# Value halves of the context turned ahead by VectorE, and a first score tile with both key halves in one matmul

## What was changed

GpSimd still splits a tile of the context once a head, but earlier in the head and with the tile's two 64-row parts exchanged. VectorE then turns each half in 32 by 32 blocks during self-attention, SyncE stores the turned block in DRAM, and for cross attention eight transfers a pair read it back straight into the value halves. The transposes of TensorE and the copies and subtractions of ScalarE and VectorE that made the values are gone; gamma is divided by the scale that the values now carry. Apart from this, the first score tile of an item multiplies the high query half with both key halves in one matmul of 256 columns, and VectorE adds the second half with the mask in an instruction of its own.

```diff
+    def turn_half(self, nc, dve, turned, halves, k, n, part):
+        if part == 0:
+            wait_apart(dve, k, self.split_done, n + 2)
+        wait_apart(dve, k, self.turned_kept, n * 32 + (16 * part + 1))
+        nc.vector.transpose(turned[:].rearrange("p c r j -> p j c r"),
+                            halves[:, part, :].bitcast(F32).rearrange("p (j c r) -> p j c r", j=NT, c=NC)).then_inc(self.turned_done, 1)
+
+    def keep_turned(self, sp, turned, k, n, part):
+        wait_apart(sp, k, self.turned_done, n * 2 + (part + 2))
+        sp.dma_start(self.values[bass.ds(n, 1), :, :, part, :].rearrange("o p c x -> p (o c) x"),
+                     turned[:].rearrange("p c r j -> p c (r j)")).then_inc(self.turned_kept, 16)
+
+    def load_values(self, sp, val, b, pair):
+        n = b * NT + pair
+        sp.wait_ge(self.turned_kept, (n + 1) * 32 + 1)
+        for c in range(NC):
+            for part in range(2):
+                sp.dma_start(val[c * 32:(c + 1) * 32, pair, part, 2:6].bitcast(F32).rearrange("s a r j -> s a (r j)"),
+                             self.values[n, :, c, part, :].rearrange("(a s) x -> s a x", s=32)).then_inc(self.values_loaded[pair], 16)
...
         def scores():
-            for t in range(NT):
+            nc.tensor.matmul(s_bank[0][:, 0:2 * P].rearrange("p (k n) -> p k n", k=2), qT[0][:, 0:P], kT_both[:, :, 0:P],
+                             start=True, stop=False)
+            nc.tensor.matmul(s_bank[0][:, 0:P], qT[1][:, 0:P], kT[0][:, 0:P], start=False, stop=True).then_inc(scores_full, 1)
+            for t in range(1, NT):
...
                 n = (t + 1) * P
+                rest = k.mask[:, S - n:S]
+                if t == 0:
+                    rest = probs[:, s_at[0]:s_at[0] + P]
+                    nc.vector.tensor_tensor(rest, s_bank[0][:, P:2 * P], k.mask[:, S - P:S], ALU.add).then_inc(masked, 1)
+                    wait_apart(dve, k, masked, i + 1)
...
-            if b == 3:
                 rows.split(nc, pool, halves, k, h)          # now beside b == 0
...
+            if b == 2:
+                rows.turn_half(nc, dve, ctx_turned, halves, k, h, 0)
...
+            if b == 3:
+                rows.turn_half(nc, dve, ctx_turned, halves, k, h, 1)
...
         values_product(FIRST + 2, 2, Z_BANK[2])
-        for pair in range(2):
-            cross.transpose_values(pe, pair)
         output_product(FIRST + 2, 0)
-        for pair in range(2, 4):
-            cross.transpose_values(pe, pair)
...
     def begin_sync(sp):
-        for t in range(NT):
-            sp.wait_ge(vt_full, t + 1)
-            source.load_tile(sp, 1, t)
+        for pair in range(1, PAIRS):
+            source.load_values(sp, val, 0, pair)
...
-            if h % 2 == 1 and exists(b + 2, B):
-                sp.wait_ge(vt_full, (b + 1) * PAIRS + (h // 2 + 1))
-                source.load_tile(sp, b + 2, h // 2)
+            if values_follow(b, h):
+                sp.wait_ge(z_full, b * PAIRS + (h // 2 + 1))
+                source.load_values(sp, val, b + 1, h // 2)
...
-                    lt = nc.tensor.matmul(z_bank[pair % 2][:], val[vp][:, j, pair, 2 * par:2 * par + 2, :].rearrange("p a d -> p (a d)"),
+                    lt = nc.tensor.matmul(z_bank[pair % 2][:], val[:, pair, vp, 4 - 4 * par:8 - 4 * par, :, j].rearrange("p a r -> p (a r)"),
                                           pT[pp][:, j, :], start=(par == 0 and j == 0 and n == 0),
...
-                if j == NT - 1 and values_follow(b, h):
-                    transpose_pair(pe, b, pair)
...
-            if values_follow(b, h):
-                pair_hi(act, b, h // 2)
...
-            if values_follow(b, h):
-                pair_lo(dve, b, h // 2)
```

More of the change, by code:

```diff
@@ L121, in __init__ @@
         self.gamma = sb("gamma", [P, 1])
-        self.nat_loaded = [sem(f"ctx_loaded{t}") for t in range(NT)]
+        self.values = nc.dram_tensor("context_turned", (B * NT, P, NC, 2, NT * 32), F32).ap()
+        self.turned_done, self.turned_kept = sem("ctx_turned"), sem("ctx_turned_kept")
+        self.values_loaded = [sem(f"ctx_values_loaded{t}") for t in range(NT)]
         self.split_loaded = sem("ctx_split_loaded")
@@ L127, in __init__, with make_room @@
         self.gamma_loaded = sem("gamma_loaded")
-    def load_tile(self, sp, b, t):
-        sp.dma_start(self.nat[t][:], self.tiles[:, bass.ds(b * NT + t, 1), :].rearrange("p o d -> p (o d)")).then_inc(self.nat_loaded[t], 16)
+    def make_room(self, plan):
+        self.halves = plan.at("ctx_halves", 125, [P, 2, D], F32R)
+        self.turned = plan.at("ctx_turned_block", 157, [P, NC, 32, NT])
     def load_split_tile(self, sp, n):
-        sp.dma_start(self.pair[:, 1, :], self.tiles[:, bass.ds(n, 1), :].rearrange("p o d -> p (o d)")).then_inc(self.split_loaded, 16)
+        for side in range(2):
+            sp.dma_start(self.pair[side * XD:(side + 1) * XD, 1, :],
+                         self.tiles[(1 - side) * XD:(2 - side) * XD, bass.ds(n, 1), :].rearrange("p o d -> p (o d)")).then_inc(self.split_loaded, 16)
     def split(self, nc, pool, halves, k, n):
@@ L139, in split @@
             pool.wait_ge(self.halves_kept, n * 16)
-        wait_apart(pool, k, self.split_loaded, n * 16 + 16)
+        wait_apart(pool, k, self.split_loaded, n * 32 + 32)
+        wait_apart(pool, k, self.turned_done, n * 2 + 1)
         nc.gpsimd.tensor_scalar(raw, raw, XSCALE, 1.0, ALU.mult, ALU.mult).then_inc(self.scaled, 1)
@@ L155, in load_halves @@
             sp.dma_start(cp[h % 2][side * XD:(side + 1) * XD, :, :].bitcast(F32),
-                         self.kept[bass.ds(b, 1), h * XD:(h + 1) * XD, :, :].rearrange("o r k d -> (o r) k d")).then_inc(self.halves_loaded[h % 2], 16)
+                         self.kept[bass.ds(b, 1), (h ^ 1) * XD:((h ^ 1) + 1) * XD, :, :].rearrange("o r k d -> (o r) k d")).then_inc(self.halves_loaded[h % 2], 16)
     def load_gamma(self, sp):
@@ L276, in attention @@
     w_turned = {n: plan.at(f"{n}_turned", 76 + 2 * i, [P, D]) for i, n in enumerate(raw)}
-    kT = halves_of("kT", 88, 2, [P, S])
+    kT_both = plan.at("kT", 88, [P, 2, S], F32R)
+    kT = [kT_both[:, i, :] for i in range(2)]
     qT = halves_of("qT", 92, 2, [P, S])
@@ L285, in attention @@
     sign_d = plan.at("sign_d", 123, [P, D])
-    halves = plan.at("ctx_halves", 125, [P, 2, D], F32R)
     pT = [halves_of(f"pT{i}", 129 + 10 * i, 5, [P, E, PCOLS]) for i in range(2)]
@@ L289, in attention @@
     raw_ffn = rows.pair
+    halves, ctx_turned = rows.halves, rows.turned
     low = sb("neg_max", [P, B, NT])
@@ L310, in attention @@
     scores_full, logits_ready, exp_done = sem("scores_full"), sem("logits_ready"), sem("exp_done")
+    masked = sem("first_masked")
     p_turn, written, landed = sem("probs_turned"), sem("turned_written"), sem("turned_landed")
@@ L380, in sync @@
         load_output(sp, 1)
+        rows.load_split_tile(sp, 0)
         exchange(0, 0)
@@ L392, in loads @@
         def loads(h, b, more):
[L394 to L397, removed]
             if b == 0:
@@ L401, in loads @@
             if b == 1:
-                wait_apart(sp, k, rows.split_done, h + 1)
+                wait_apart(sp, k, rows.split_done, h + 2)
                 load_gate_up(sp, "wu", h)
@@ L416, in loads @@
                 wait_apart(sp, k, f_turn, h * 3 + 3)
-                rows.load_split_tile(sp, h)
+                rows.load_split_tile(sp, h + 1)
                 if more:
@@ L423, in step @@
             exchange(h * B + b + 2, b % 2, lambda: loads(h, b, more))
+            if b == 2:
+                rows.keep_halves(sp, halves, k, h)
+                rows.keep_turned(sp, ctx_turned, k, h, 0)
             if b == 3:
@@ L426, in step @@
                 keep_signs(h, 2)
-                rows.keep_halves(sp, halves, k, h)
+                rows.keep_turned(sp, ctx_turned, k, h, 1)
         with sp.Fori(0, H - 2) as h:
@@ L441, in sync @@
             rows.load_halves(sp, cross.cp, 0, item)
-        sp.wait_ge(f_turn, (H - 1) * 3 + 3)
-        rows.load_split_tile(sp, H - 1)
+        cross.first_values(sp)
         for m in (1, 2):
@@ L499, in gpsimd @@
         weight_lo("wo", H)
+        rows.split(nc, pool, halves, k, H - 1)
         halves_lo(FIRST + 1, 1)
@@ L505, in gpsimd @@
         halves_lo(FIRST + 3, 1)
-        rows.split(nc, pool, halves, k, H - 1)
-        pool.wait_ge(rows.split_done, H + 1)
         cross.begin_gpsimd(pool)
@@ L754, in scalar @@
         halves_hi(FIRST + 3, 1)
-        for pair in range(2):
-            cross.values_hi(act, pair)
         cross.first_queries_hi(act)
-        for pair in range(2, 4):
-            cross.values_hi(act, pair)
         z_hi_of(3)
@@ L790, in rows_of_scores @@
                 n = (t + 1) * P
+                rest = k.mask[:, S - n:S]
[3 more added lines that the diff above has]
+                    wait_apart(dve, k, masked, i + 1)
                 nc.vector.tensor_tensor_reduce(
                     out=probs[:, s_at[t]:s_at[t] + n], in0=s_bank[t][:, 0:n],
```

(65 more changed lines are left out.)

## What the kernel has to compute

```python
# x, context: (4, 512, 512); self-attention: 16 heads of 128; cross attention: 8 heads of 64 ROWS
k, q, v = W_K @ x, W_Q @ x, W_V @ x                       # per head
attn = softmax(masked(q @ k.T) / sqrt(128)); z = attn @ v
x = layernorm(x + W_O @ z)
kh = vh = context.reshape(B, 8, 64, 512)                  # keys and values are the same rows
qh = x.reshape(B, 8, 64, 512)
sm = softmax(einsum('bhdq,bhdl->bhql', qh, kh) / sqrt(64))
x = layernorm(x + gamma * einsum('bhql,bhdl->bhdq', sm, vh))
x = layernorm(x + ternary_ffn(x))
```

## The kernel as it stood

| what | value |
|---|---|
| time, median of 3 (range) | 1452.11 us (1451.76 to 1452.25) |
| the profiled execution: time, span | 1452.37 us, 1450.6 us |
| busy over the span: PE, DVE, ACT, POOL | 98%, 74%, 49%, 45% |
| 60 to 920 us (self-attention): PE, DVE busy | 860.00, 615.64 us of 860 |
| 1010 to 1210 us (cross attention): PE, DVE, ACT busy | 195.24, 176.51, 161.23 us of 200 |
| PE waiting between 940 and 1230 us: for zT_last_lo, zT_lo, val_lo | 3.5, 3.2, 1.3 us |
| PE waiting between 100 and 900 us | none listed |
| val_lo subtractions, DVE | 16, 0.686 us each |
| transfers xs<-rows_pair, issue to landing | 3.7 us |

### One profiled run, no edit

How to read it: one execution, slowest core, us unless ns; L and a number is a source line. 1 busy time by engine, 2 the same in 40 slices (tenths; PEclk the granted TensorE clock), 3 DMA queues, 4 the chain that set the end, 5 groups by cost and what they waited for, 6 DMA issues and landing times.

```text
span 1450.6 us, 23330 instructions
## 1 busy us (share of the span) xinstructions
PE 1417.1 (98%) x6912; PEld 1138.4 (78%) x6912; DVE 1078.4 (74%) x2330; ACT 712.1 (49%) x1528; POOL 655.1 (45%) x523
## 2 busy tenths in 40 slices
PE   8999999999999999999999999979999999999998
PEld 7788888888888888888888888867877875655665
DVE  5677676777777776767677776788999887698846
ACT  3544445444444444453535444447878874333333
POOL 1334435344253443443433525355668883344434
PEclk9999999999999999999999999998999999999999
DMA  7566666666666666666666666675556734101101
GB/s 199 141 177 179 192 163 187 175 181 177 175 175 184 168 176 181 181 192 162 179 171 183 175 170 190 183 205 131 132 127 160 193 103 153 37 1 66 38 29 59
DMA packets 210606, 219.33 MB, mean 151 GB/s; under 512 B 99712, under 2 KB 177536, under 8 KB 210560
## 3 DMA queue, kind: packets, MB, share of 16 engines
q1 hardware_dynamic: 209408, 218.24, 54.0%
q10 hardware_dynamic: 1152, 0.52, 0.2%
HBM read 128.98 MB, written 81.85 MB: 145 GB/s over the span
## 4 chain that ended last, share of the span: by engine, by line
PE 85%; DVE 6%; POOL 3%; DMA 2%; ACT 2%; issue 1%; SPq 1%; POOLq 0%; DVEq 0%; ACTq 0%
PE bank L520 35%; PE bank L558 12%; PE bank L527 8%; PE bank L545 8%; PE bank L1669 7%; PE bank L1657 6%; PE bank L1205 3%; PE bank L1159 2%; PE bank L1174 2%; DMA xs<-rows_pair 1%; POOL xprobs L1088 1%; DVE xpT_lo L1316 1%; DVE xneg_max L1309 1%; DMA turned_scratch<-turned 1%; ACT xprobs L1247 1%
## 5 line engine op out<-in xcount | busy, mean ns | idle before, releaser
L663 ACT ACTIVATE probs<-probs,neg_max 128x128 f32<-128x128 f32 (+3 forms) x256 | 142.5, 557 | 357.8 <-DVE neg_max L791 350.3
L473 POOL TENSOR_TENSOR v_lo<-placed,v_hi 128x512 fp32r<-128x512 f32 x63 | 81.8, 1298 | 350.1 <-ACT v_hi L669 350.1
L475 POOL TENSOR_TENSOR pT_lo<-placed,pT_hi 128x1280 fp32r<-128x1280 f32 x63 | 186.4, 2959 | 0.0
L851 DVE SCALAR_TENSOR_TENSOR acc<-bank,prob_recip,acc 128x512 f32<-128x512 f32 x256 | 174.8, 744 | 6.3 <-PE bank L558 1.4
L1625 POOL TENSOR_TENSOR prod_lo<-prod,prod_hi 128x512 fp32r<-128x512 f32 x64 | 85.2, 1332 | 130.8 <-ACT prod_hi L1707 130.8
L791 DVE CUSTOM_DVE_ANT_0 probs<-bank,mask 128x128 f32<-128x128 f32 (+3 forms) x256 | 117.2, 480 | 8.4
L766 DVE TENSOR_TENSOR qT_lo<-bank,qT_hi 128x512 fp32r<-128x512 f32 x64 | 44.2, 690 | 104.9 <-ACT qT_hi L651 104.9
L803 DVE STREAM_TRANSPOSE turned<-probs 128x256 f32<-128x256 f32 (+1 forms) x384 | 113.9, 362 | 0.0
L1088 POOL TENSOR_SCALAR xprobs<-xprobs,xprob_recip 128x512 f32<-128x512 f32 x128 | 86.3, 693 | 58.4 <-DVE xprob_recip L1320 58.3
L1669 PE MATMUL bank<-wdT_f32r,prod_hi 128*128 128x512 f32 x256 | 111.6, 436 | 0.8 <-POOL prod_lo L1625 0.6
L1247 ACT ACTIVATE xprobs<-bank,xneg_max 128x512 f32<-128x512 f32 x128 | 88.7, 694 | 40.5 <-DVE xneg_max L1309 38.8
(11 more groups left out here) (162 smaller groups left out, 3838.7 us busy)
## 6 DMA issues: line engine op xcount, KB each, us to landing
turned_scratch<-turned SPq DMA_DIRECT2D x64, 896.0 KB, 3.8
placed<-turned_scratch SPq DMA_DIRECT2D x252, 224.0 KB, 4.2
cp<-context_halves SPq DMA_DIRECT2D x64, 256.0 KB, 4.0
context_halves<-ctx_halves SPq DMA_DIRECT2D x16, 512.0 KB, 4.9
xs<-rows_pair SPq DMA_DIRECT2D x60, 128.0 KB, 3.7
acc<-in_x_dram SPq DMA_DIRECT2D x16, 256.0 KB, 4.9
rows<-in_L_attn_W_V_dram SPq DMA_DIRECT2D x64, 64.0 KB, 2.2
rows<-in_L_attn_W_O_dram SPq DMA_DIRECT2D x64, 64.0 KB, 2.7
```

The costliest lines, as they stand in the source:

```text
L475: nc.gpsimd.tensor_tensor(pT[par][1][:], landed_probs(landing), pT[par][0][:].bitcast(F32), ALU.subtract).then_inc(p_lo, 1)
L663: nc.scalar.activation(probs[:, cols], probs[:, cols], ACT.Exp, bias=low[:, par, t:t + 1], scale=-1.0, accum_out=total[:, par, t:t + 1]).t ...
L851: nc.vector.scalar_tensor_tensor(out=acc[:, b * NT + t, :], in0=s_bank[t][:], scalar=recip[:, b, t:t + 1], in1=acc[:, b * NT + t, :], op0= ...
```

## On the chip

About level: a run takes 0.26% less time than it did.

| | median us (range, runs) | ratio to the kernel before, 95% interval |
|---|---|---|
| before, same session | 1451.83 (1448.55 to 1454.12, 9) | |
| changed | 1447.40 (1445.03 to 1449.43, 9) | 0.9974 (0.9963 to 0.9984) |

The change saves 4.4 us, 0.26%. The profiled execution took 1445.03 us with a span of 1443.1 us; it is the fastest of its nine, so its distance to the profiled execution before (1452.37 us, 7.3 us more) is larger than that of the medians.

What follows compares the result with a forecast made beforehand. TensorE was taken to bound the kernel where the change acts. From 1452 us, 15 us of savings came off and 4 us for transfers went on, giving 1441 us, 8 in 10 between 1433 and 1453 us.

Steps and rivals of the forecast that it cites:

- The score tile's term: Self-attention's first score tile: two weight loads instead of three save 0.09 us an item, 6 us over 64 items.
- The passage was forecast: Between the stages: one transpose group (0.9 us) and four VectorE subtractions go, the latter worth 2 to 3 us.
- The term for cross attention: Cross attention: twelve groups of value transposes go, 5.3 us, and the low half's wait, 1.3 us in all.
- the premise that what is cut from TensorE's stream comes off the end: Both attention stages: TensorE bounds the kernel, so its cut work shortens the time if nobody else becomes late.
- The charge for the transfers: SyncE's queue: 0.3 us for each of twelve pairs, 4 us in all with 24 issues at the stage's start.
- The 2.4 us in hand: Cross attention: estimated slack of the next key and query loads, from the pace of 6.6 us an item.
- The strongest way to the other side: Cross attention: eight issues push every second item's loads 2.5 us late, 30 us in all, 1467 us; slower overall 0.16.

## Looking back

### Why the prediction had the side right and not the size

The prediction was 1441 us, 10.8 us below the kernel before, in a range of 1433 to 1453 us; the kernel took 1447.4 us, 4.4 us less than before. The forecast added up 6 us saved by joining the first score tile, 9 us saved by taking the transposes of the values from TensorE, and 4 us lost to the transfers that replace them. The side came out right by the first of these terms alone.

**The main cause of the measured outcome: the score tile gives all of it, and the turned values give nothing.** The kernel before with only the new score tile took 1444.14 us against 1450.35 us (ratio 0.9961, 0.9949 to 0.9973). The changed kernel with the old score tile, so with only the values part, took 1452.12 us (1.0012, 1.0000 to 1.0023), where 9 less 4 us, so 5 us saved, had been forecast.

**The score tile's term was right.** It was 0.09 us an item, 6 us in all, because three short matmuls are paced by weight loads 0.11 us apart and one of them goes. Measured: 14.787 to 14.680 us an item, 6.4 us over the loop. VectorE's extra instruction (0.25 us) and the turned blocks did fit into its gaps: the item's length is the same in the changed kernel as with the tile alone. The Trainium skill, in "TensorE: Matmul & The Clock Gate", section "LDWEIGHTS (loading the stationary operand)", gives columns divided by 1.2 as the nanoseconds of a load, an estimate of 107 for 128 columns. The spacing of 0.11 us in this trace agrees; the 0.19 us that a row gives as the duration of one load is longer.

**Where the values part lost its gain.** Two pairs of traces differ by the values part alone, one pair with the old score tile and one with the new:

| stage | forecast | with the old tile | with the new tile |
|---|---|---|---|
| passage between the stages | 3 to 4 us shorter | 46.7 to 47.7 us | 44.5 to 46.2 us |
| cross attention | 6.6 us shorter, less most of the 4 us for the transfers | 214.5 to 212.8 us | 215.6 to 214.4 us |

The larger miss is the passage. In cross attention the part gained 1.2 and 1.7 us, which is hardly more than the 1.6 us by which two traces with the same code there differ.

**The passage was forecast 3 to 4 us shorter and became 1.0 to 1.7 us longer.** This step failed because the forecast counted the work taken from TensorE and VectorE and not the new place of GpSimd's work. The last context split now runs on GpSimd 1.3 us before TensorE starts the last scores of self-attention, and not 22.7 us after. SyncE's queue waits for it before reading back the next probabilities: its issue began 2.0 us after the start of the last scores instead of 0.6 us ahead of it. ScalarE waited 3.94 us for them instead of 1.12, TensorE 3.2 us for `acc` instead of 1.0. With that read put first, in a kernel that also issues the value loads one item later, the passage fell by 3.3 us (46.8 to 43.5 us) and the time by 2.1 us. That passage is 3.2 us shorter than the one before the change, at about the same mean clock (0.85 and 0.86). How much of this belongs to the values part is open: with the score tile alone the passage took 44.5 us, in a trace with a higher clock (0.89).

**The term for cross attention failed: 5.3 us for twelve groups of transposes, 1.3 us for the wait behind them.** TensorE did lose that work. But few pairs of items became faster. By the starts of the value products one pair of fifteen took 12.83 us, and the others, apart from the last, which has no scores left to make, took 13.3 to 14.9 us; before it was 13.0 to 15.0 us. Between the profiles before and after the stage kept its length (214.5 and 214.4 us). Added up from the starts: 5.2 us of transposes gone; time beyond the usual unit of 1.60 us up from 10.8 to 15.3 us; 0.5 us from a unit that is 0.004 us longer. In the two pairs of traces of the table that time rose by 3.0 and 3.8 us. Of the 4.5 us more between before and after, two kinds of step hold the most. Steps that begin a new item's scores lost 5.9 us instead of 1.0 us, waiting for its loads or for ScalarE, which itself stood for the query loads (3.8 us instead of 0.7). Steps that begin to turn a new item's probabilities, which wait for GpSimd to normalise them, lost 2.7 us instead of 1.0. The low value half's wait, about 0.15 us a pair, went the other way. The step that failed is the premise that what is cut from TensorE's stream comes off the end: TensorE's waits for ScalarE, GpSimd and the query loads, up to 1.8 us each, took most of the place of the transposes.

**The charge for the transfers, 4 us, cannot be told apart from that loss.** The eight issues took 3.6 to 4.4 us of the queue and made the key loads of most second items 1.1 to 2.6 us late, as forecast. The 2.4 us in hand that the forecast estimated was the best case and not the rule: in the trace before, the queries of the fifteen even items landed 0.1 to 2.4 us ahead of the item's first score product, and for six of them 0.1 or 0.2 us. The strongest way to the other side, 1467 us by loads pushed past their need, happened when the same issues were moved one item later: 1468.33 us, with ScalarE 23.8 us in its wait for queries. That the two numbers are so close is luck, since it was mostly the odd items' loads that came late, by 1 to 4.5 us, and the clock fell too. Taking the issues into the queue's own gap, which halved the lateness of the even items' loads, left the stage at 213.9 us, 0.5 us less than in the changed kernel and within the spread of the traces. So no run shows what this order in the queue costs in the changed kernel. The added bytes (231.90 MB moved instead of 219.33) did not slow the query loads of the kernel with the issues in the gap: they landed within 0.2 us of their old delay. What holds that kernel, in steps that wait for GpSimd (2.8 us) or for ScalarE behind VectorE and query loads, was not taken apart.

**The longer weight loads were not in the sum and did not need to be.** They went from 189 to 309 ns because the weights are 16 bytes apart. The Trainium skill, in "SBUF — State Buffer", section "Specifications (TRN2)", says that SBUF has 16-byte lines and that an access which moves to a new line pays a penalty; the trace agrees in kind. Read in a row, the weights took 188 ns to load and the stage was no shorter (214.9 against 213.9 us).

What stays open: the split of the loss in cross attention, and why the values part alone is 1.8 us slower in its median when its stages other than the start sum to about 0.6 us less than before. The granted clock goes with it. It was 0.993 with the values part alone and 0.995 before, in the medians, and among the runs with the values part alone the slowest had 0.989 and the fastest 0.995; no run separates the clock from the waits.

### What to carry to other kernels

Where short matmuls are paced by their weight loads and two of them share the stationary operand, joining them can pay: here 64 fewer loads gave 6.2 us for 0.25 us of VectorE an item. Work taken from the busiest engine is worth its length only as far as the engines and queues behind it have slack in the same stretch; ask this item by item, and not from the absence of waits in a trace in which the work still stands. When data is prepared early and read back, look at what the single issuing queue has in hand between two loads, and at each place where it waits in order for the preparing engine: moving eight issues by one item cost 21 us here, and one wait ahead of an unrelated read 2.1 us of time. Before a stage length of a single trace is called a gain, compare it with traces of the same code: here they differ by 1.6 us.

### What the runs showed of the hardware

A weight load of 128 float32 columns takes 189 ns when they are neighbours and 309 ns when every fourth is read, and in a stream of 512-column matmuls 0.23 us apart this hardly shows: a full unit took 1.602 us and 1.606 us. Eight transfers of 64 KB cost the issuing queue 3.6 to 4.4 us, as against 1.1 us for two of 256 KB, though each lands in 2.3 us (median). After TensorE had waited 3.15 us in the passage, 512-column matmuls started 0.43 us apart at the lower clock, as against 0.23 us at full clock. With the value loads one item later, and TensorE waiting up to 4.7 us for ScalarE, the mean granted clock over an execution was 0.985, as against 0.993 for the changed kernel.
